# A graph layer followed by a mixture of experts on one core: the end of the message stage and the bulk weight loads rearranged

### What is the reference?

```python
def gnn(x1n, edges, coeffs, src, dst, paths):          # 625 nodes, 20000 edges, 512 = 16 segments x 32
    x1 = x1n[src].reshape(-1, 16, 32)
    x2 = edges.reshape(-1, 16, 32)
    i1, i2, i3 = paths.T                               # 64 paths
    contrib = coeffs[None, :, None] * x1[:, i1] * x2[:, i2]
    edge_out = zeros.at[:, i3].add(contrib)
    return zeros.at[dst].add(edge_out.reshape(-1, 512))

x = x + gnn(layernorm(x), edge_attr, coeffs, src, dst, paths)
h = layernorm(x)
shared = sum(silu(h @ sWg[e]) * (h @ sWu[e]) @ sWd[e] for e in range(2))
probs = softmax(h @ Wr)                                # 64 experts
top_w, top_i = top_k(probs, 6); top_w = top_w / top_w.sum(-1)
routed = sum(silu(h @ Wg[e]) * (h @ Wu[e]) @ Wd[e] * gate[:, e] for e in range(64))
out = x + shared + routed + h                          # every matrix is 512 x 512 f32
```

### What does the change do?

Placing rows moves from the last sub-step of a group to the one before. The last sub-step of the last group is contracted in two halves of four products each, with the selection of the part before between them. TensorE gets nine extra matmuls with the identity between the steps of the last part, their result unused. The shared weights and all loads behind them wait for a semaphore that TensorE raises behind its jump. TensorE's wait for the shared weights moves from ahead of the layer norm's transposes to behind the routing's matmuls.

```diff
+    half_ok = sem("half_ok")
...
+                if p == HP // 2 - 1 and k == SUB - 1 and at(t, NG - 1):
+                    ins.then_inc(half_ok, 1)
                 if p == HP - 1:
                     ins.then_inc(part_ok, 1)
...
+    def contract_half(t, s, half):
+        k, w = SUB - 1, HP // 2 * EXT
+        if half == 0:
+            pe.wait_ge(half_ok, 1)
+        else:
+            pe.wait_ge(part_ok, SUB * t + k + 1)
+        for r in range(CW):
+            for h in range(QW):
+                ins = pe.matmul(edge_bank(k // 2)[WIN * h:WIN * (h + 1), HP * EXT + w * half:HP * EXT + w * (half + 1)],
+                                onehot[s][:, CW * h + r, :], pr[k % 2][:, CW * h + r, w * half:w * (half + 1)],
+                                start=r == 0, stop=r == CW - 1)
+        if half == 1:
+            ins.then_inc(part_used, 1)
+
+    def stay_warm(n):
+        for _ in range(n):
+            pe.matmul(edge_bank(PARTS - 2)[:, 0:P], ident[:, :], ident[:, :], start=True, stop=True)
...
         for k in range(SUB):
-            contract(t, s, k, chunks)
+            last = t == NG - 1 and k == SUB - 1
+            if last:
+                contract_half(t, s, 0)
+            else:
+                contract(t, s, k, chunks)
...
             if q >= 0 and k % 2 == 1:
                 select(q // PARTS, q % PARTS)
+            if last:
+                contract_half(t, s, 1)
...
-            if k == SUB - 1:
+            if k == SUB - 2:
                 place_rows(t, nrow[:, t:t + 1])
+    stay_warm(3)
     turn(NG - 1, PARTS - 1)
     evict_turned(NG - 1, PARTS - 1)
+    stay_warm(4)
     select(NG - 1, PARTS - 1)
     evict_sums(NG - 1)
+    stay_warm(2)
     put(NG - 1, range(NB), stop=True)
...
+    past_extra = sem("past_extra")
+    pe.nop().then_inc(past_extra, 1)
     sync.wait_ge(part_used, nparts)
+    sync.wait_ge(past_extra, 1)
     shw = [load_shared(0, *shared)]
     load_expert(2, 2)
...
     keep_clock(4)
-    pe.wait_ge(*shw[0])
     for b in range(NB):
...
     route(NB - 1)
+    pe.wait_ge(*shw[0])
     shared_up_part(0, BEU, 1, 0, 7)
```

### Where does the old version spend its time?

One profiled execution on the slowest core, in us unless ns is written; L12 is line 12 of the kernel. 1 busy time (PEld: TensorE's weight loads), 2 busy tenths in 40 slices (PEclk: granted clock), 3 DMA queues, 4 the chain that ended last, 5 costly groups with the idle time before them and its releaser, 6 DMA issues.

```text
span 1056.4 us, 20671 instructions
## 1 busy us (share of the span) xinstructions
PE 874.9 (83%) x7145; PEld 473.7 (45%) x7146; DVE 561.4 (53%) x1321; ACT 226.9 (21%) x580; POOL 335.2 (32%) x390
## 2 busy tenths in 40 slices
PE   0266677677767768799999999999997999989988
PEld 0033333333334434475454644646444445435455
DVE  6499999999999999575211111121111121211116
ACT  1032222233232221331211111111210221211110
POOL 4554324334434420023323232233232332332220
PEclk9999999999999899999999999999998999999999
DMA  7967667567567654757999999999999999999928
GB/s 220 351 188 242 199 206 252 177 219 250 176 215 250 199 200 161 287 223 258 385 391 397 393 392 399 385 399 387 391 394 409 375 387 399 391 393 390 408 76 342
DMA packets 70374, 321.10 MB, mean 304 GB/s; under 512 B 12908, under 2 KB 13061, under 8 KB 48344
## 3 DMA queue, kind: packets, MB, share of 16 engines
q1 hardware_dynamic: 48050, 260.82, 64.3%
q0 software_dynamic: 21248, 56.55, 16.8%
q10 hardware_dynamic: 934, 1.80, 0.6%
HBM read 308.55 MB, written 13.62 MB: 305 GB/s over the span
## 4 chain that ended last, share of the span: by engine, by line
PE 64%; DVE 15%; issue 9%; DVEq 8%; DMA 1%; POOL 1%; ACT 0%; ACTq 0%; POOLq 0%
PE ps L1262 22%; DVE big L611 12%; PE ps L1320 11%; PE ps L630 9%; PE ps L875 7%; DVEq L609 5%; PE ps L1197 4%; PE ps L902 3%; DVEq L602 3%; PE ps L1294 2%; PE ps L1255 2%; POOL big L340 1%; PE ps L1314 1%; DVEq L611 1%; DMA big<-in_dst 1%
## 5 line engine op out<-in xcount | busy, mean ns | idle before, releaser
L611 DVE TENSOR_TENSOR big<-big 128x512 f32 (+1 forms) x640 | 383.8, 673 | 14.2 <-DMA big<-xn_d,idx 14.2
L630 PE MATMUL ps<-big,mixed 128*32 128x256 f32 x2512 | 168.4, 408 | 132.8 <-DVE big L611 132.8
L1262 PE MATMUL ps<-big 128*64 128x512 f32 x1024 | 238.3, 608 | 16.5 <-issue 15.5
L340 POOL DMA_INDIRECT big<-xn_d,idx x157 | 155.4, 990 | 211.7 <-PE ps L630 163.1
L630 PEld LDWEIGHTS ps<-big,mixed 128*32 128x32 f32 x2512 | 79.0, 115 | 225.6 <-DVE big L611 153.3
L1154 POOL DMA_INDIRECT big<-h_d,idx x64 | 62.9, 983 | 359.8 <-issue 278.1
L1272 DVE TENSOR_TENSOR mixed<-big,ps 128x256 f32<-128x256 f32 x64 | 26.9, 421 | 269.5 <-ACT big L1269 269.1
L1262 PEld LDWEIGHTS ps<-big 128*64 128x64 f32 x1024 | 69.0, 139 | 142.3 <-issue 139.4
L1320 PE MATMUL ps<-big,mixed 128*64 128x256 f32 x1024 | 124.6, 385 | 0.1
L1223 POOL DMA_INDIRECT y_d<-big,sia x74 | 75.3, 1017 | 118.9 <-DVE big L1333 98.8
L1320 PEld LDWEIGHTS ps<-big,mixed 128*64 128x64 f32 x1024 | 67.9, 136 | 34.4 <-issue 2.9
(11 more groups left out here) (213 smaller groups left out, 651.3 us busy)
## 6 DMA issues: line engine op xcount, KB each, us to landing
big<-in_L_ffn_Wg SPq DMA_DIRECT2D x64, 1024.0 KB, 16.2
big<-in_L_ffn_Wu SPq DMA_DIRECT2D x64, 1024.0 KB, 21.1
big<-in_L_ffn_Wd SPq DMA_DIRECT2D x64, 1024.0 KB, 16.6
big<-in_edge_attr SPq DMA_DIRECT2D x39, 1024.0 KB, 6.0
big<-y_d SPq DMA_DIRECT2D x10, 768.0 KB, 10.1
big<-xn_d,idx POOLq DMA_INDIRECT x157, 4.0
big<-in_L_ffn_sWg SPq DMA_DIRECT2D x2, 1024.0 KB, 11.0
big<-in_L_ffn_sWu SPq DMA_DIRECT2D x2, 1024.0 KB, 13.8
```

The lines of the kernel that those rows point to most:

```text
L340: pool.indirect_dma_start(xs[s][:, c, :], None, xn_d[:, :], bass.IndirectOffsetOnAxis(ap=table[:, c0 + c:c0 + c + 1], axis=0)).then_inc(x_ ...
L611: ins = dve.tensor_tensor(pr[k % 2][:, 0:chunks, EXT * p:EXT * (p + 1)], xs[s][:, 0:chunks, ds(o1, EXT)], es[s][:, 0:chunks, ds(o2, EXT)], ...
L630: ins = pe.matmul(edge_bank(k // 2)[WIN * h:WIN * (h + 1), h0:h0 + HP * EXT], onehot[s][:, CW * h + r, :], pr[k % 2][:, CW * h + r, :], st ...
L1262: ins = pe.matmul(bank(k2)[TA * h:TA * (h + 1), :].rearrange("p (w f) -> p w f", w=2), xgT[k2][:, k, 0:TA], gu[:, :, k, W * h:W * (h + 1)] ...
```

### What were the times without the change?

| what | value |
|---|---|
| time, median of 3 runs | 1060.78 us (1060.06 to 1062.83) |
| profiled execution: time | 1057.62 us |
| profiled execution: span | 1056.4 us |
| TensorE busy | 874.9 us (83%) |
| VectorE busy | 561.4 us (53%) |
| DMA, mean over the span | 304 GB/s |
| DMA, 640 to 1000 us | 393 GB/s, TensorE busy 344.69 of 360 us |

### Did it help?

New time over old: 1.0097, so slower.

The changed kernel took 1072.0 us (median of 4 runs, 1070.99 to 1073.82) against 1060.99 us before: ratio 1.0097, 95% interval 1.0076 to 1.0118. It is slower by 11.0 us. The profiled execution took 1070.99 us, its span 1069.8 us; TensorE was busy 884.8 us (83%) and the DMA queues moved 300 GB/s over the span.

A forecast was written before the change was run, and what follows sets the result against it. It took the last part's path into an expert stage with TensorE and DMA queues nearly full; the gather's delay hides the 0.8 us gain, so the end slips about 2.5 us: 1063.3 us, between 1059.5 and 1066.0.

The forecast's parts named there:

- Early gain: Last part's turn, eviction and halves: moving the row placing gains 0.6 us, the halves 0.2 us, together 0.8 us.
- A quicker jump: First jump: TensorE starts the clock-keeping matmuls before 438.83 us, but VectorE's normalized rows come hardly sooner.
- The loads some 10 us later: Shared weights, issued at 427.02 us before, wait for TensorE's jump until about 437 to 438.
- The store of the normalized rows queues behind the loads: Six loads take 15.0 us, the store 3.1 us, landing near 457 to 458; first gather waits, TensorE's turn slips to 462 to 464.
- The end slips by 2.5 us net: Kernel end: the gather's delay against the early gain slips it about 2.5 us; the wait hides the 0.8 us.
- The warming matmuls fill waits: Extra matmuls between the last part's steps run in TensorE's waits; no time was put down for them.

### Why was the prediction wrong: the position of code was left out, and the clock?

The kernel became slower by 11.0 us. The prediction had 2.5 us (1063.3, at most 1066.0), from one of the two causes, the late loads. The step that failed is its sum at the end: it had no term for the code that the change adds, which costs 5.2 us in the changed kernel and 15 us alone, and it carried TensorE's wait for the first gathered rows on at its own length, without the lower clock behind it.

The runs divide the 11 us like this ("gate" is SyncE's wait that holds the bulk weight loads back until TensorE is past the jump ahead of the layer norm; "skipped" matmuls stand in the block that TensorE jumps over; time in us, gaps of TensorE at the jump ahead of the layer norm and at the jump behind the experts; "shift" is by how many matmuls TensorE's code behind the first jump lies later than before):

| kernel | shift | bulk loads | first gap | last gap | time |
|---|---|---|---|---|---|
| before | 0 | as before | 2.7 | 2.0 | 1060.7 |
| placing, halves, warming; 39 skipped matmuls | 64 | as before | 2.5 | 2.1 | 1059.6 |
| gate alone | 0 | behind the jump | 0.0 | 2.5 | 1066.5 |
| whole change; 39 skipped matmuls | 64 | behind the jump | 0.1 | 2.1 | 1066.8 |
| whole change | 25 | behind the jump | 2.75 | 5.4 | 1072.0 |
| whole change without the gate | 25 | as before | 8.8 | 6.1 | 1074.9 |
| whole change, expert 2's loads behind the store | 25 | behind the jump | 3.5 | 6.4 | 1075.0 |
| before; 25 skipped matmuls | 25 | as before | 8.7 | 6.1 | 1075.7 |

The main cause is the position of TensorE's code: at the position that the change gives it the kernel took 1072 us or more with the gate and without it, and with the code pushed on and the gate out nothing of the loss is left (1059.6 us). The 25 matmuls that the change adds (16 by halving one contraction, 9 for warming) push everything behind them along. Alone, as code that is never entered, that costs 15 us. In the changed kernel it costs 5.2 us (1072.0 against 1066.8 with the code pushed on to a shift of 64); there the gate shortens the first gap from 8.8 to 2.75 us. The length of the jump is not the cause: the changed kernel has its 25 matmuls ahead of the block that is jumped over, not inside it. The second cause is the gate: with the code at a harmless place, holding the bulk loads back until TensorE is past its jump costs 7.2 us (1059.6 to 1066.8). At the shift that the change has, the kernel with the gate is the faster one by 2.9 us (1074.9 to 1072.0), which the intervals don't tell from nothing: there the gate costs nothing that can be seen. The last part, placing earlier, halves and warming, brings 1.1 us (1060.7 to 1059.6), not told apart from nothing. Minus 1.1, plus 7.2, plus 5.2 make 11.3 us by construction, against the measured 11.0; taken in the other order the position is 15.3 us and the gate minus 2.9. The position costs time in either order, which is why it is called the main cause.

The position also shows between the two jumps. From the second expert to the last, the four traces at a shift of 25 lost 1.9 to 3.6 us against the kernel before; the three others at 0 or 64 gained up to 1.0 or lost 0.2. Each is one execution, and why the experts take longer is not shown.

How a position can cost time is read from the records of the instruction queue q8, which moves 16,384 bytes a packet. At the two jumps a packet took 0.9 to 1.7 us, and where TensorE stood waiting it went on 1.3 to 2.4 us after one had landed. At the last jump the kernel before has one such packet in the gap, at 1022.5 us; the changed one has two in a row, at 1030.9 and 1034.0, with TensorE going on at 1036.6. At the first jump, with the whole change and the loads in flight, packets come at 435.2 and 441.0 us, 5.8 apart, and TensorE goes on at 444.1, behind the second; with the loads held back, at 431.6 and 434.8, 3.2 apart, and TensorE goes on at 437.8. With the code in its old place the same two packets come, but TensorE doesn't wait for the second: in the kernel before they stand at 435.6 and 441.5 and TensorE goes on at 438.8, with the gate alone at 432.6 and 435.8 and it goes on at 436.0. So the shifted code waits for a second fetch behind the jump, and beside bulk loads that fetch comes later. The records don't name the engine that a packet was for; that these packets are TensorE's is read from their times. A shift of 64 matmuls, each issued as two weight loads and two passes, is 256 instructions; with it both gaps are back at 2.5 and 2.1 us (0.1 and 2.1 with the gate). The Trainium skill ("Advanced Engine Details and Errata", ISA Cache) gives a cache line of 16 KB, 256 instructions; the packet size and the gaps of these two runs agree with it.

Point by point:

- Early gain, put at 0.8 us: right. The put began 1.04 us earlier.
- A quicker jump: failed. TensorE went on 1.0 us earlier, which is the early gain and no more, as the gap stayed at 2.75 us: by the packets above the shifted code waited for two fetches where it had waited for one. With the code in its old place the gate did take the gap from 2.72 to 0.
- The loads some 10 us later: too much. They started 7.2 us later, at 434.25, while the put's matmuls still ran (its last pass started at 434.49), so the semaphore that TensorE raises behind them came ahead of their end.
- The store of the normalized rows queues behind the loads and lands near 457 to 458, and the gather waits: right, and its time in part by luck. The gather was released by the store at 457.89; but the six loads, put at 15.0 us, took 19.7 (434.25 to 453.94), which made up for their earlier start, and the forecast's own terms come to 456. The gather took 6.7 us beside expert 3's loads, where 4 us had been taken from the kernel before; TensorE's turn of its rows was put at 462 to 464 and came at 464.67.
- The end slips by 2.5 us net: this step failed. In TensorE's wait of 4.96 us its granted clock fell to 1.2 GHz, and a shift of 4.1 us at the turn was 6.5 us behind the first expert's matmuls. The wait was priced at its own length, and nothing was put down for the place of the code, which is behind the last gap and, as far as the traces go, behind the further 1.9 us of the experts.
- The warming matmuls fill waits: right for the time they run, but their code, and that of the halves, was not priced at all. That code is what cost most: the last jump alone, some 590 us later, gave away 3.4 us of gap and 1.6 us in the slower passes behind it.

### What carries over to other kernels?

A change that adds instructions to an engine moves all its later code; where that engine takes a far jump, compare the gap behind the jump in both traces ("issue" with nothing that holds the engine), and test it by writing dead code into a block that is skipped, which changes the position of what follows (and the length of the jump) while nothing more runs. Before a bulk load is moved later, follow what stands behind it on its queue and what will run beside it: here a small store and a gather of 96 rows were on the critical path. Price a wait of TensorE of several microseconds with the slower matmuls that may follow it: here a shift of 4.1 us became 6.5.

### What did the runs show of the hardware that was not expected?

- Instructions that never run cost 15 us of 1060.6 (ratio 1.0137, interval 1.012 to 1.0154) by moving the code behind them, and 39 more of the same kind took 5.2 us off the changed kernel and 15.3 us off the one with the loads free (1074.9 to 1059.6).
- Bulk loads and instruction fetches meet: with the code at the change's place the first jump left a gap of 8.7 to 8.8 us with the loads in flight (387 GB/s in the gap) and 2.75 us with them held back. With the code in its old place it took 2.7 and 0 us. The two instruction packets at that jump came 5.8 to 5.9 us apart in the four kernels with the loads in flight, and 3.1 to 3.7 us apart in the four with them held back.
- TensorE was recorded busy for all of 13.5 us while its granted clock stayed at 0.50 (1.2 GHz), from 443.0 to 456.5 us, in transposes and routing matmuls behind a wait of 2.1 us; this is the changed kernel with 39 skipped matmuls. The kernel before did that work at a granted clock of 1.00, and so did the kernel with the gate alone, behind a wait of 2.4 us. What made the difference is not shown.
- A gather of 96 rows was turned 4.0 us after its issue on queues that were running empty, 6.8 us after it beside expert 3's three weight loads, and 7.5 us after it beside those and the end of expert 2's.
